# A recommender tower on one core: three of seven fp32 pair products split into rounded parts by GpSimd

## The chip, the cores and the metric

The kernel runs on 1 core of one Trainium2 chip. The metric is the device time of one execution in microseconds (us).

## What is computed

Embeddings of 39 fields (16 numbers each) are gathered for 512 examples. Three cross layers follow, each with 128 outputs per embedding dimension; their sums over the dimension and a dense context go through a small MLP. Cut to what matters:

```
e = stack([tbl_f[ids[:, f]] for f in range(39)], axis=1)        # 512 x 39 x 16
xk = e
for W in (f0, f1, f2):                                          # (39*39, 128), (128*39, 128), (128*39, 128)
    z = einsum('bfd,bgd->bfgd', e, xk).reshape(b, f * g, d)
    xk = einsum('bpd,pm->bmd', z, W); outs.append(xk)
z = concatenate(outs, axis=1).sum(axis=-1)                      # 512 x 384
h = maximum(concatenate([z, dense_ctx], axis=1) @ W_top1 + b_top1, 0)
h = maximum(h @ W_top2 + b_top2, 0)
y = h @ W_top3
```

## The kernel before

**Tiles and steps.** A tile is 8 examples by 16 dimensions, 128 columns; there are 64 tiles, and a step (`GROUPS` = 3 tiles, 384 columns) handles three of them, so there are 22 steps, of which the last has one tile. Steps 0 and 1 stand alone, then a loop runs over pairs of steps, and the last ones are written out again.

**Layer 1 (pair products).** f0 is folded to its symmetric half, so that layer 1 is a sum over 7 chunks of shifted products: VectorE multiplies a repeated copy of x0 by a shifted one (`multiply_pairs`, L599, 117 partitions by 384 columns, into one of three buffers `pairs`), and TensorE multiplies each by its piece of `w0` in fp32 into the bank `x1_ps` (`sum_pairs`, L760; the profile shows one such product as two records). The pair products of step s+1 are made and summed during step s.

**Layer 2 (Y chunks).** x1 is split into a rounded part `x1_hi` (ScalarE, `round_x1`) and the rest `x1_lo` (VectorE, `rest_of_x1`). For each tile TensorE forms 10 Y chunks of 512 columns (the last has 384), each of three matmuls with rounded operands (L774, L775, L776), into five PSUM banks in turn. Y chunks of a step are numbered `at` = 0 to 29, ten a tile. A chunk's bank comes free when it has been weighted by x0: chunks 2, 5 and 8 of a tile by VectorE alone (L635, four multiply-adds from PSUM), the others by ScalarE (L505) into `acc_v`, `acc_g` or `prod`. VectorE adds the products of the chunks 3, 6 and 9 (L642), GpSimd those of 4 and 7 (L420, 128x512). At a tile's end VectorE merges the two sums (`merge`, L649), which waits for GpSimd's sum of chunk 7, and during the next tile's chunks 2 and 3 folds them (L655) and makes X2 (L662). TensorE uses X2 behind chunk 8 (`make_s`, L784).

**What sets the order.** Each engine's program is written out by hand in the order of `at`: `AT_MULTIPLY` says behind which Y chunk VectorE makes which pair product, `AT_SUM` behind which one TensorE sums it, `AT_R0` and `AT_ROWS` place small ones. GpSimd's program has six places a step, ahead of its six sums; there it issues the 8 gathers (L410, indirect DMAs) of the steps s+2 and s+3 (`GATHERS_AT`), in tile 0 two and one. It also copies the row ids of a step (`take_rows`, L396) at the fourth place. SyncE writes the gathered rows to DRAM and loads x0 repeated and shifted, once the last pair product of the step before has been made. All buffers are guarded by counting semaphores.

**Start and end.** Layer 1 of step 0 runs from PSUM, ahead of everything; behind the steps comes layer 3, for which GpSimd makes the rests of w2 (L459, 128x384 into the rounded type), and the MLP.

Of the kernel before, what the change touches and what calls it, by code (L numbers as in the profile page):

```python
# [108 lines left out]
def program(nc, ids, offsets, table, identity, spread, w0_upper, w0_lower, w1, w2, dense, wt1,  # L109
# [4 lines left out]
    with ctx:  # L114
# [276 lines left out]
        def _(gp):  # L391
            def take_rows(s, par, pair):

                wait(gp, gather_done[par], pair * SPT * 16)
                gp.sem_inc(waits_over, 1)
                nc.gpsimd.tensor_copy(rows_now[:, par, :],  # L396
                                      rows_sb[:, bass.ds(s * SPT, SPT)]).then_inc(rows_taken, 1)

# [553 lines left out]
```

## Time and profile before

| | |
|---|---|
| median of 3 runs | 654.81 us (653.75 to 655.09) |
| the profiled execution's own time | 653.43 us |
| its span, first to last instruction | 651.6 us |
| busy share of the span: TensorE, VectorE, ScalarE, GpSimd | 98%, 85%, 83%, 59% |
| mean granted TensorE clock | 0.997 |

The busy time of TensorE is that of pipelined matmuls, so it is read by the distance from start to start. Steps 2 to 19 repeat with the same period; step 9 (273.30 to 300.00 us) stands for them. Its tiles are 8.9 us each.

### The profile page before, as it was taken

Reading aid. Unit: us, or ns where it says so; the run is one execution under the profiler, and the core shown is the slowest. Engines: PE = TensorE matmul, PEld = TensorE weight load, DVE = VectorE, ACT = ScalarE, POOL = GpSimd, SP = SyncE. Lnnn points to the kernel's source line nnn. Section 1 sums busy time; section 2 is a strip of 40 time slices with the busy share of each in tenths; the row PEclk is TensorE's granted clock in tenths of the full one; section 3 lists DMA queues with packets and bytes.
Section 4 is the critical chain, followed back from the end, with each engine's and each line's share of the span. In section 5 each row is a group of like instructions: output and inputs, shape, how many; then the busy total and the mean of one; then the engine's idle time right before and its main releaser. Section 6 shows DMA issues by size and latency. Waiting matters only on the chain.

```text
span 651.6 us, 13225 instructions
## 1 busy us (share of the span) xinstructions
PE 638.3 (98%) x2641; PEld 484.2 (74%) x2641; DVE 554.8 (85%) x1400; ACT 541.2 (83%) x1893; POOL 382.3 (59%) x341
## 2 busy tenths in 40 slices
PE   6889999999999999999999999999999999999998
PEld 6467777777777777777777777777777777786673
DVE  1688998988989889898998988988989889898982
ACT  4188798998988989889899898998988989898861
POOL 6786675565665656665766665566655656333430
PEclk9899999999999999999999999999999999999999
DMA  6173123022130230212202113022130330202100
GB/s 229 18 209 98 37 69 101 11 92 82 23 97 11 91 98 8 96 26 77 99 12 91 44 59 98 12 91 69 35 97 11 92 95 11 95 4 77 57 1 0
DMA packets 29801, 42.75 MB, mean 66 GB/s; under 512 B 16772, under 2 KB 25468, under 8 KB 27313
## 3 DMA queue, kind: packets, MB, share of 16 engines
q1 hardware_dynamic: 24019, 41.18, 19.4%
q0 software_dynamic: 5632, 1.35, 2.4%
q8 instruction: 7, 0.11, 0.1%
q14 instruction: 13, 0.11, 0.0%
q10 hardware_dynamic: 130, 0.00, 0.0%
HBM read 39.23 MB, written 1.91 MB: 63 GB/s over the span
## 4 chain that ended last, share of the span: by engine, by line
PE 91%; DVE 3%; ACT 2%; issue 2%; POOL 1%; DMA 1%; DVEq 0%; ACTq 0%
PE y_ps L775 21%; PE y_ps L774 21%; PE y_ps L776 21%; PE x_ps L760 14%; PE s_ps L784 5%; PE y_ps L861 1%; PE y_ps L860 1%; POOL gathered L445 1%; PE y_ps L862 1%; ACT prod L505 1%; PE y_ps L876 1%; DVE acc_v L642 1%; PE y_ps L867 1%; DVE acc_v L635 1%; DVE pairs L599 1%
## 5 line engine op out<-in xcount | busy, mean ns | idle before, releaser
L505 ACT ACTIVATE prod<-y_ps,x_rows 128x128 f32<-128x128 f32 x1216 | 338.0, 392 | 42.8 <-PE y_ps L776 36.3
L774 PE MATMUL y_ps<-w_hi,x_hi 128*128 128x512 f32 (+1 forms) x640 | 308.1, 481 | 1.8 <-ACT x_hi L478 1.2
L420 POOL TENSOR_TENSOR acc_g<-acc_g,prod 128x512 f32<-128x512 f32 x128 | 174.9, 1366 | 170.9 <-ACT prod L505 169.5
L775 PE MATMUL y_ps<-w_lo,x_hi 128*128 128x512 f32 (+1 forms) x640 | 249.6, 390 | 0.0
L776 PE MATMUL y_ps<-w_hi,x_lo 128*128 128x512 f32 (+1 forms) x640 | 249.1, 389 | 0.0
L635 DVE SCALAR_TENSOR_TENSOR acc_v<-y_ps,x_rows,acc_v 128x128 f32<-128x128 f32 x768 | 215.3, 342 | 4.8 <-PE y_ps L776 2.4
L410 POOL DMA_INDIRECT gathered<-in_table,rows_now x168 | 179.7, 1070 | 54.0 <-issue 31.7
L642 DVE TENSOR_TENSOR acc_v<-acc_v,prod 128x512 f32<-128x512 f32 (+1 forms) x192 | 135.8, 707 | 52.5 <-ACT prod L505 51.7
L774 PEld LDWEIGHTS y_ps<-w_hi,x_hi 128*128 128x128 f32 x640 | 120.3, 188 | 45.6 <-ACT x_hi L478 1.8
L775 PEld LDWEIGHTS y_ps<-w_lo,x_hi 128*128 128x128 f32 x640 | 120.7, 189 | 40.4
L776 PEld LDWEIGHTS y_ps<-w_hi,x_lo 128*128 128x128 f32 x640 | 120.2, 188 | 25.6
L760 PE MATMUL x_ps<-pairs,w 117*128 117x384 f32 (+1 forms) x308 | 121.4, 476 | 1.8 <-DVE pairs L599 1.8
L599 DVE TENSOR_TENSOR pairs<-x_rep,x_shifted 117x384 f32<-117x384 f32 (+1 forms) x147 | 90.9, 618 | 0.3 <-DMA x_shifted<-x_scratch 0.3
L505 ACT ACTIVATE acc_v<-y_ps,x_rows 128x128 f32<-128x128 f32 x256 | 73.4, 383 | 9.6 <-PE y_ps L776 9.6
L505 ACT ACTIVATE acc_g<-y_ps,x_rows 128x128 f32<-128x128 f32 x256 | 74.4, 398 | 0.8 <-PE y_ps L776 0.2
L760 PEld LDWEIGHTS x_ps<-pairs,w 117*128 117x128 f32 x308 | 57.8, 189 | 15.3 <-issue 2.0
L649 DVE TENSOR_TENSOR acc_v<-acc_v,acc_g 128x512 f32<-128x512 f32 x64 | 44.0, 687 | 4.8
L784 PE MATMUL s_ps<-x_diag,x 128*128 128x320 f32 x128 | 45.0, 433 | 0.3 <-DVE x L662 0.3
L484 ACT ACTIVATE S<-s_ps 128x320 f32 (+1 forms) x64 | 29.1, 455 | 12.2 <-PE s_ps L784 9.9
L725 DVE TENSOR_TENSOR s_lo<-S,s_hi 128x512 fp32r<-128x512 f32 x33 | 28.4, 922 | 1.4 <-ACT s_hi L563 1.3
L784 PEld LDWEIGHTS s_ps<-x_diag,x 128*128 128x128 f32 x128 | 24.1, 189 | 7.0 <-DVE x L662 1.1
L655 DVE TENSOR_TENSOR acc_v<-acc_v 128x256 f32<-128x256 f32 x64 | 26.5, 414 | 0.0
(80 smaller groups left out, 285.2 us busy)
## 6 DMA issues: line engine op xcount, KB each, us to landing
x_shifted<-x_scratch SPq DMA_DIRECT2D x20, 1228.5 KB
x_rep<-x_scratch SPq DMA_DIRECT2D x21, 175.5 KB
x_diag<-x_rows SPq DMA_DIRECT2D x176, 7.5 KB
gathered<-in_table,rows_now POOLq DMA_INDIRECT x168
S<-in_w SPq DMA_DIRECT2D x6, 416.0 KB, 7.3
w_raw<-in_w SPq DMA_DIRECT2D x1, 1344.0 KB, 7.1
x_scratch<-gathered SPq DMA_DIRECT2D x21, 58.5 KB
wt_sb<-in_wt SPq DMA_DIRECT2D x1, 768.0 KB
```

The source lines that it names most:

```text
L410: nc.gpsimd.indirect_dma_start(out=gathered[:, par, r * DIM:(r + 1) * DIM], out_offset=None, in_=table, in_offset=bass.IndirectOffsetOnAxi ...
L420: nc.gpsimd.tensor_tensor(acc_g[:, tp, 0:width], acc_g[:, tp, 0:width], prod[:, SLOT[c], 0:width], ALU.add).then_inc(g_op, 1)
L505: last = nc.scalar.activation(into[:, i * CROSS:(i + 1) * CROSS], y_bank(c)[:, i * CROSS:(i + 1) * CROSS], ACT.Copy, scale=x0_rows[:, par, ...
L599: nc.vector.tensor_tensor(pairs[0:rows, buf, 0:width], x0_rep[0:rows, 0:width], shifted, ALU.mult).then_inc(pairs_ready, 1)
L635: nc.vector.scalar_tensor_tensor(lane, y_bank(c)[:, i * CROSS:(i + 1) * CROSS], x0_rows[:, par, t, f:f + 1], lane, ALU.mult, ALU.add).then ...
L642: nc.vector.tensor_tensor(acc_v[:, tp, lanes], acc_v[:, tp, lanes], prod[:, SLOT[c], lanes], ALU.add).then_inc(v_op, 1)
L649: nc.vector.tensor_tensor(acc_v[:, tp, :], acc_v[:, tp, :], acc_g[:, tp, :], ALU.add).then_inc(folded, 1)
L760: mm(out, w0[0:rows, w], pairs[0:rows, buf, 0:width], start=first, stop=final).then_inc(pairs_used, 1)
L774: mm(y, hi, w1_hi[:, w], start=True, stop=False)
L775: mm(y, hi, w1_lo[:, w], start=False, stop=False)
L776: mm(y, lo, w1_hi[:, w], start=False, stop=True).then_inc(y_for_vector if KIND[c] == MULT_V else y_for_scalar, 1)
L784: mm(s_ps[:, 0:SPT * FCOLS], x2[:, tp, :], x0_diag[:, par, t, :], start=True, stop=True).then_inc(s_made, 1)
```

## The change

Of the seven pair products of a step, the chunks 0, 2 and 4 are no longer multiplied by TensorE in fp32. GpSimd rounds the product (`tensor_copy` into `pairs_hi`) and subtracts (`pairs_lo`), `w0` is split once in the same way (by ScalarE and VectorE at the start), and TensorE multiplies hi by hi, hi by the weights' rest, and the product's rest by hi: three matmuls with rounded operands in place of one in fp32. Step 0's own seven products stay in fp32. The pair products and their sums move to other places of the order, at least four Y chunks apart from each other; the row ids are copied by VectorE behind Y chunk 10 instead of by GpSimd. VectorE's wait for a buffer of `pairs` that was split is one for GpSimd's subtract. `ids_sb` and `wt1_context_raw` now share other tensors' space.

```diff
-AT_MULTIPLY = [2, 3, 5, 8, 11, 14, 17]
-AT_SUM = [7, 10, 13, 16, 19, 22, 25]
+SPLIT = [0, 2, 4]
+SPLIT_BUFS = 2
+SPLIT_AT = [(0,), (2,), (4,), (), (), ()]
+SPLIT_AT_FIRST = [(), (), (0,), (2,), (4,), ()]
+AT_ROWS_TAKEN = 10
+AT_MULTIPLY = [1, 2, 3, 8, 11, 14, 16]
+AT_SUM = [9, 10, 14, 15, 19, 20, 25]
 AT_R0 = 29
-AT_MULTIPLY_FIRST = [12, 13, 15, 17, 19, 21, 23]
-AT_SUM_FIRST = [15, 17, 19, 21, 23, 25, 26]
+AT_MULTIPLY_FIRST = [11, 12, 13, 16, 17, 19, 21]
+AT_SUM_FIRST = [18, 19, 20, 21, 24, 25, 28]
...
+            def split_pairs(s, c):
+                width, k = tiles_of(s) * P, SPLIT.index(c)
+                hi = pairs_hi[:, k % SPLIT_BUFS, 0:width]
+                both = pairs[:, c % PAIR_BUFS, 0:width]
+                gp.wait_ge(pairs_ready, s * PAIR_CHUNKS + c + 1)
+                gp.sem_inc(waits_over, 1)
+
+                if k >= SPLIT_BUFS:
+                    gp.wait_ge(pairs_used, s * PAIR_CHUNKS + SPLIT[k - SPLIT_BUFS] + 1)
+                else:
+                    gp.wait_ge(pairs_used, s * PAIR_CHUNKS)
+                gp.sem_inc(waits_over, 1)
+                nc.gpsimd.tensor_copy(hi, both).then_inc(pairs_hi_ready, 1)
+                gp.wait_ge(pairs_hi_ready, splits_to(s, c))
+                nc.gpsimd.tensor_tensor(pairs_lo[:, k % SPLIT_BUFS, 0:width], both, hi,
+                                        ALU.subtract).then_inc(pairs_lo_ready, 1)
+
...
-                                if GATHERS_AT[at][0] == 0:
-                                    take_rows(s + 3, 1 - par, pair + 1 + par)
                                 gather(s + 3, 1 - par, pair + 1 + par, GATHERS_AT[at])
+                            if has(s, 1):
+                                for chunk in split_at[at]:
+                                    split_pairs(s + 1, chunk)
                         add(s, par, t, c)
...
                 if c >= PAIR_BUFS:
-                    dve.wait_ge(pairs_used, s * PAIR_CHUNKS + c - PAIR_BUFS + 1)
...
+                    if c - PAIR_BUFS in SPLIT and not first:
+                        dve.wait_ge(pairs_lo_ready, splits_to(s, c - PAIR_BUFS))
+                    else:
+                        dve.wait_ge(pairs_used, s * PAIR_CHUNKS + c - PAIR_BUFS + 1)
...
+                        if at == AT_ROWS_TAKEN and has(s, 3):
+                            take_rows(s + 3, 1 - par, pair + 1 + par)
                         if has(s, 1):
                             if at in multiplies_at(s):
                                 multiply_pairs(s + 1, 1 - par, multiplies_at(s).index(at))
...
+            dve.wait_ge(rows_known, 1)
+            take_rows(1, 1, 0)
             dve.wait_ge(gather_done[0], SPT * 16)
+            take_rows(2, 0, 1)
...
+                if c in SPLIT and not (isinstance(s, int) and s == 0):
+                    k = SPLIT.index(c)
+                    pe.wait_ge(pairs_lo_ready, splits_to(s, c))
+                    if isinstance(s, int) and s == 1:
+                        pe.wait_ge(w0_lo_ready, 1)
+                    hi = pairs_hi[0:rows, k % SPLIT_BUFS, 0:width]
+                    lo = pairs_lo[0:rows, k % SPLIT_BUFS, 0:width]
+                    mm(out, w0_hi[0:rows, k, :], hi, start=first, stop=False)
+                    mm(out, w0_lo[0:rows, k, :], hi, start=False, stop=False)
+                    mm(out, w0_hi[0:rows, k, :], lo, start=False, stop=final).then_inc(pairs_used, 1)
+                else:
+                    pe.wait_ge(pairs_ready, i + 1)
+                    mm(out, w0[0:rows, w], pairs[0:rows, buf, 0:width], start=first,
+                       stop=final).then_inc(pairs_used, 1)
```

How the order moves. GpSimd's program of before, the first half of a step, up to the middle of tile 1 (`DMA` is a gather, `COPY` the row ids, `acc_g<-acc_g,prod` a sum):

```order
L410 DMA gathered<-in_table,rows_now 117x16 x2
L420 TENSOR_TENSOR acc_g<-acc_g,prod 128x512
L410 DMA gathered<-in_table,rows_now 117x16
L420 TENSOR_TENSOR acc_g<-acc_g,prod 128x512
L410 DMA gathered<-in_table,rows_now 117x16
L420 TENSOR_TENSOR acc_g<-acc_g,prod 128x512
L396 COPY rows_now<-rows_sb 117x8
```

GpSimd's program of the change at the same place (`CAST` is the rounding copy, `pairs_lo` the subtract):

```order
L418 DMA gathered<-in_table,rows_now 117x16 x2
L443 CAST pairs_hi<-pairs 117x384
L445 TENSOR_TENSOR pairs_lo<-pairs,pairs_hi 117x384
L428 TENSOR_TENSOR acc_g<-acc_g,prod 128x512
L418 DMA gathered<-in_table,rows_now 117x16
L443 CAST pairs_hi<-pairs 117x384
L445 TENSOR_TENSOR pairs_lo<-pairs,pairs_hi 117x384
L428 TENSOR_TENSOR acc_g<-acc_g,prod 128x512
L418 DMA gathered<-in_table,rows_now 117x16
L443 CAST pairs_hi<-pairs 117x384
L445 TENSOR_TENSOR pairs_lo<-pairs,pairs_hi 117x384
L428 TENSOR_TENSOR acc_g<-acc_g,prod 128x512
```

Each of the first three sums of a step now stands behind a copy and a subtract; tile 0 has two of these pairs, tile 1 one, and the copy of the row ids is gone.

VectorE's program of before, from a step's start to the end of tile 0 (taken from a step whose pair products are 128 columns wide; in the others they are 384; x4 are the multiply-adds of one Y chunk):

```order
L635 SCALAR_TENSOR_TENSOR acc_v<-y_ps,x_rows,acc_v 128x128 x4
L655 TENSOR_TENSOR acc_v<-acc_v 128x256
L599 TENSOR_TENSOR pairs<-x_rep,x_shifted 117x128
L642 TENSOR_TENSOR acc_v<-acc_v,prod 128x512
L662 TENSOR_TENSOR x<-acc_v 128x128
L599 TENSOR_TENSOR pairs<-x_rep,x_shifted 117x128
L635 SCALAR_TENSOR_TENSOR acc_v<-y_ps,x_rows,acc_v 128x128 x4
L599 TENSOR_TENSOR pairs<-x_rep,x_shifted 117x128
L642 TENSOR_TENSOR acc_v<-acc_v,prod 128x512
L635 SCALAR_TENSOR_TENSOR acc_v<-y_ps,x_rows,acc_v 128x128 x4
L599 TENSOR_TENSOR pairs<-x_rep,x_shifted 117x128
L642 TENSOR_TENSOR acc_v<-acc_v,prod 128x384
```

VectorE's program of the change at the same place:

```order
L635 TENSOR_TENSOR pairs<-x_rep,x_shifted 117x384
L676 SCALAR_TENSOR_TENSOR acc_v<-y_ps,x_rows,acc_v 128x128 x4
L696 TENSOR_TENSOR acc_v<-acc_v 128x256
L635 TENSOR_TENSOR pairs<-x_rep,x_shifted 117x384
L683 TENSOR_TENSOR acc_v<-acc_v,prod 128x512
L703 TENSOR_TENSOR x<-acc_v 128x128
L635 TENSOR_TENSOR pairs<-x_rep,x_shifted 117x384
L676 SCALAR_TENSOR_TENSOR acc_v<-y_ps,x_rows,acc_v 128x128 x4
L683 TENSOR_TENSOR acc_v<-acc_v,prod 128x512
L676 SCALAR_TENSOR_TENSOR acc_v<-y_ps,x_rows,acc_v 128x128 x4
L635 TENSOR_TENSOR pairs<-x_rep,x_shifted 117x384
L683 TENSOR_TENSOR acc_v<-acc_v,prod 128x384
```

Pair product 0 has moved ahead of the first multiply-adds, and pair product 2 from behind the second ones to ahead of them, so that five instructions with two SBUF inputs (L696, L635, L683, L703, L635) stand in a row.

## Rows read from the trace of the kernel before

**Rows 1.** The page: the chain that ended last, share of the span by engine.

```profile
PE 91%; DVE 3%; ACT 2%; issue 2%; POOL 1%; DMA 1%; DVEq 0%; ACTq 0%
```

**Rows 2.** Windows: length, busy us of PE, PEld, DVE, ACT, POOL; PEclk, DMA share.

```profile
273.30:300.00 26.70, 26.70 (x113) 20.66 (x113) 23.72 (x64) 23.81 (x87) 16.68 (x15) 1.00 0.21 62
273.30:282.20 8.90, 8.90 (x40) 7.08 (x40) 8.50 (x25) 8.44 (x32) 6.47 (x6) 1.00 0.03 3
298.00:300.00 2.00, 2.00 (x11) 1.65 (x10) 1.63 (x4) 2.00 (x9) 1.71 (x2) 1.00 0.05 17
```

**Rows 3.** Timeline of TensorE, chunks 7 to 17 of step 9 (start us, duration us).

```profile
278.54 0.40 PE L775 MATMUL y_ps<-w_lo,x_hi 128*128 128x512 f32 x1
...
279.01 0.81 PE L760 MATMUL x_ps<-pairs,w 117*128 117x384 f32 x2
...
279.89 0.40 PE L775 MATMUL y_ps<-w_lo,x_hi 128*128 128x512 f32 x1
...
281.25 0.34 PE L776 MATMUL y_ps<-w_hi,x_lo 128*128 128x384 f32 x1
281.43 0.39 PE L774 MATMUL y_ps<-w_hi,x_hi 128*128 128x512 f32 x1
...
287.94 0.69 PE L774 MATMUL y_ps<-w_hi,x_hi 128*128 128x512 f32 x1
```

**Rows 4.** Timeline of GpSimd, tiles 0 and 1 of step 9 (start us, duration us).

```profile
276.33 1.00 POOL L410 DMA_INDIRECT gathered<-in_table,rows_now  x1 [0.30 <-issue]
...
280.66 1.11 POOL L410 DMA_INDIRECT gathered<-in_table,rows_now  x1 [0.19 <-issue]
281.80 1.29 POOL L420 TENSOR_TENSOR acc_g<-acc_g,prod 128x512 f32<-128x512 f32 x1
...
290.10 1.08 POOL L410 DMA_INDIRECT gathered<-in_table,rows_now  x1 [0.90 <-POOL rows_now L396]
```

**Rows 5.** Timeline of VectorE, tiles 0 and 1 of step 9 (start us, duration us).

```profile
275.54 0.67 DVE L649 TENSOR_TENSOR acc_v<-acc_v,acc_g 128x512 f32<-128x512 f32 x1
276.14 1.12 DVE L635 SCALAR_TENSOR_TENSOR acc_v<-y_ps,x_rows,acc_v 128x128 f32<-128x128 f32 x4
277.18 0.41 DVE L655 TENSOR_TENSOR acc_v<-acc_v 128x256 f32<-128x256 f32 x1
277.51 0.55 DVE L599 TENSOR_TENSOR pairs<-x_rep,x_shifted 117x384 f32<-117x384 f32 x1
277.98 0.68 DVE L642 TENSOR_TENSOR acc_v<-acc_v,prod 128x512 f32<-128x512 f32 x1
278.58 0.28 DVE L662 TENSOR_TENSOR x<-acc_v 128x128 f32<-128x128 f32 x1
...
284.12 0.69 DVE L649 TENSOR_TENSOR acc_v<-acc_v,acc_g 128x512 f32<-128x512 f32 x1
...
285.19 1.12 DVE L635 SCALAR_TENSOR_TENSOR acc_v<-y_ps,x_rows,acc_v 128x128 f32<-128x128 f32 x4
```

**Rows 6.** Timelines of VectorE and GpSimd, steps 9 and 10.

```profile
281.52 1.13 DVE L635 SCALAR_TENSOR_TENSOR acc_v<-y_ps,x_rows,acc_v 128x128 f32<-128x128 f32 x4
282.57 0.95 DVE L599 TENSOR_TENSOR pairs<-x_rep,x_shifted 117x384 f32<-117x384 f32 x1
...
314.36 0.42 DVE L655 TENSOR_TENSOR acc_v<-acc_v 128x256 f32<-128x256 f32 x1
...
315.50 0.55 DVE L599 TENSOR_TENSOR pairs<-x_rep,x_shifted 117x384 f32<-117x384 f32 x1
...
314.49 2.71 POOL L420 TENSOR_TENSOR acc_g<-acc_g,prod 128x512 f32<-128x512 f32 x1 [1.96 <-ACT prod L505]
```

**Rows 7.** All instructions of the lines L459 and L396: count, shortest, median, longest.

```profile
L459 POOL TENSOR_TENSOR w_lo<-w_raw,w_hi x11: 997/1208/1454, 603.8 to 628.5; 128x384 fp32r<-128x384 f32 x11
...
L396 POOL COPY rows_now<-rows_sb x21: 179/182/723, 15.1 to 529.3; 117x8 int32 x16, 117x8 int32<-117x8 int32 x5
```

**Rows 8.** Timeline of VectorE at the start of the kernel.

```profile
16.46 0.56 DVE L699 TENSOR_TENSOR S<-gathered,S 117x384 f32<-117x384 f32 x1 [8.73 <-DMA gathered<-in_table,rows_sb]
```

More of the change, by code:

```diff
@@ L391, in _ @@
         def _(gp):
[L392 to L397, printed above, removed]
             def gather(s, par, pair, which):
@@ L421, in add @@
                                         prod[:, SLOT[c], 0:width], ALU.add).then_inc(g_op, 1)
+            def split_pairs(s, c):
[13 more added lines that the diff above has]
+                                        ALU.subtract).then_inc(pairs_lo_ready, 1)
             def step(s, par, pair):
+                split_at = SPLIT_AT_FIRST if isinstance(s, int) and s == 0 else SPLIT_AT
                 for t in range(tiles_of(s)):
@@ L540, in _ @@
             copy_rows(0, 0, 0)
+            act.wait_ge(w0_ready, 1)
+            nc.scalar.activation(
+                w0_hi[:, :, :], w0[:, :].rearrange("p (c h) -> p c h", h=CROSS)[:, 0:5:2, :],
+                ACT.Copy).then_inc(w0_hi_ready, 1)
             round_x1(0, 0)
@@ L593, in multiply_pairs, with take_rows @@
                     dve.wait_ge(x0_loaded, loads_to(s))
+                first = isinstance(s, int) and s == 0
                 if c >= PAIR_BUFS:
-                    dve.wait_ge(pairs_used, s * PAIR_CHUNKS + c - PAIR_BUFS + 1)
-                else:
-                    wait(dve, pairs_used, (s - 1) * PAIR_CHUNKS + max(
-                        i for i in range(PAIR_CHUNKS) if i % PAIR_BUFS == c) + 1)
+                    if c - PAIR_BUFS in SPLIT and not first:
+                        dve.wait_ge(pairs_lo_ready, splits_to(s, c - PAIR_BUFS))
+                    else:
+                        dve.wait_ge(pairs_used, s * PAIR_CHUNKS + c - PAIR_BUFS + 1)
+                elif not first:
+                    before = max(i for i in range(PAIR_CHUNKS) if i % PAIR_BUFS == c)
+                    if before in SPLIT and not (isinstance(s, int) and s == 1):
+                        dve.wait_ge(pairs_lo_ready, splits_to(s - 1, before))
+                    else:
+                        dve.wait_ge(pairs_used, (s - 1) * PAIR_CHUNKS + before + 1)
                 nc.vector.tensor_tensor(pairs[0:rows, buf, 0:width], x0_rep[0:rows, 0:width],
                                         shifted, ALU.mult).then_inc(pairs_ready, 1)
+            def take_rows(s, par, pair):
+                wait(dve, gather_done[par], pair * SPT * 16)
+                nc.vector.tensor_copy(rows_now[:, par, :],
+                                      rows_sb[:, bass.ds(s * SPT, SPT)]).then_inc(rows_taken, 1)
             def rest_of_x1(s, par):
@@ L710, in _ @@
             sum_x1(0, 0)
-            run_steps(dve, step)
+            dve.wait_ge(w0_hi_ready, 1)
+            nc.vector.tensor_tensor(
+                w0_lo[:, :, :], w0[:, :].rearrange("p (c h) -> p c h", h=CROSS)[:, 0:5:2, :],
+                w0_hi[:, :, :], ALU.subtract).then_inc(w0_lo_ready, 1)
+            run_steps(dve, step, 2)
             fold(TILES - 1, (TILES - 1) % 2)
@@ L758, in sum_pairs @@
                 first, final = c == 0, c == PAIR_CHUNKS - 1
-                pe.wait_ge(pairs_ready, i + 1)
-                mm(out, w0[0:rows, w], pairs[0:rows, buf, 0:width], start=first,
-                   stop=final).then_inc(pairs_used, 1)
+                if c in SPLIT and not (isinstance(s, int) and s == 0):
[8 more added lines that the diff above has]
+                    mm(out, w0_hi[0:rows, k, :], lo, start=False, stop=final).then_inc(pairs_used, 1)
+                else:
+                    pe.wait_ge(pairs_ready, i + 1)
+                    mm(out, w0[0:rows, w], pairs[0:rows, buf, 0:width], start=first,
+                       stop=final).then_inc(pairs_used, 1)
             def y_chunk(s, par, t, c):
```

14 lines of the change are left out of this document (10 added, 4 removed).

## The prediction

> **What bounds the kernel now.** I read the page first, then the busy time of a step, then the timelines of three engines over one step. TensorE makes up 91% of the chain that ended last [rows 1]; in the step from 273.30 to 300.00 us it is busy for all 26.70 us at a granted clock of 1.00, the upper of its two levels (2.4 GHz) [rows 2]. So any work taken from TensorE shortens a step, as long as nobody else becomes late. VectorE is close behind: 8.50 of the 8.90 us of tile 0 [rows 2]. The step repeats with a period of 26.7 us. What matters next is how much later each partner may be before TensorE waits. Y chunk c+5 needs the PSUM bank of chunk c, so VectorE's four multiply-adds of chunk 12 must be through before chunk 17 starts. In this step they end at 286.31 (the second block of four in [rows 5] starts at 285.19 and takes 1.12), and chunk 17 starts at 287.94 [rows 3]: 1.6 us of slack, the figure that the rest turns on.
>
> **TensorE's gain.** From one second product of a Y chunk (L775) to the next it is 0.70 us without a pair product in between: 278.54 to 279.01 is two of its three matmuls, 0.47. With one in between it is 279.89 - 278.54 = 1.35 [rows 3]. An fp32 pair product (two records, 384 columns) thus costs 0.65 us. A rounded matmul of 384 columns costs 281.43 - 281.25 = 0.18 (0.175 over the three of that chunk), so three of them cost 0.525. Each split product saves 0.12 us, three save 0.36 a step, and 20 steps of full width make 7.2 us.
>
> **GpSimd's cost.** Each split adds a copy and a subtract over 384 columns. The subtract is like L459, a subtract of 384 columns into the rounded type: 0.997 us at the least [rows 7]; I take 1.0. No row shows a copy of this size. It lies between 0.18 us (8 columns, the least in [rows 7]) and the 1.0 of the two-input form; with one input read instead of two I take the middle, 0.5. The gap between the copy and the subtract that waits for it is between nothing (280.66 + 1.11 against 281.80) and the 0.90 behind the row-id copy [rows 4]; I take 0.1. Three splits are 4.8 us a step, two of them in tile 0, where GpSimd already has three gathers and two sums. The row-id copy that leaves it stood in tile 1 (0.18 and a gap of 0.90), so it relieves the wrong tile.
>
> **The shared resource.** The rows show that GpSimd's arithmetic and VectorE's instructions with two SBUF inputs never run together. The pair product at 282.57 took 0.95 instead of 0.55, because it began inside the GpSimd sum of 281.80 to 283.09. GpSimd's sum at 314.49 took 2.71 instead of 1.29: it could only begin at 315.93, just before VectorE's pair product of 315.50 to 316.05 ended, so it sat out VectorE's whole run of four, which had begun with the fold of 314.36 [rows 6]. The four multiply-adds from PSUM that started at 281.52, under the same sum, took their usual 1.13 [rows 6]. The Trainium skill, page SBUF — State Buffer, section "SBUF: two separate sides", calls this an exclusive lock of a shared port pair that whoever starts first keeps for the whole instruction. The trace agrees, and shows more: back-to-back VectorE instructions keep it for the whole run. If it went by turns, as I read the rule, GpSimd's subtract would come in after one instruction and VectorE would be late instead: its sum would be +1.5 us a step rather than the +1.4 below.
>
> **Tile 0 of a step, laid out again** with the rows' durations. Start to start on VectorE: fold 0.33, pair product 0.47, sum of a product 0.60, X2 0.20, four multiply-adds 1.04 [rows 5].
> - The merge stays at 275.54. Pair product 0 now follows at 276.14 (at = 1), the multiply-adds of chunk 2 move to 276.6 to 277.7, fold to 277.65 at the earliest, and behind it stand pair 1, the sum of chunk 3, X2 and pair 2 in one run (pair 2 stood behind chunk 5 before).
> - GpSimd ends its two gathers at 277.33 [rows 4], copies from 277.45 to 277.95, and fold waits until then. The run of five takes VectorE to 279.98 and keeps GpSimd out until about 279.85. The subtract ends at 280.85.
> - TensorE, with the product moved from at = 7 to 9, would want it at 280.77: a wait of 0.3.
> - The sum of chunk 4 follows on GpSimd, 280.9 to 282.2; VectorE's sum of chunk 6 waits for it and ends at 282.75, the multiply-adds of chunk 8 at 283.9.
> - GpSimd gathers (282.4 to 283.5) and copies for split 2 (283.6 to 284.1). VectorE's pair 3 and the sum of chunk 9 come next and hold it until 284.85. Subtract to 285.85, sum of chunk 7 to 287.2.
> - The merge needs that sum: 287.3, against 284.12 before [rows 5].
> From the merge to the end of chunk 12's multiply-adds it was 286.31 - 284.12 = 2.2 us; the row-id copy adds 0.15. They end at 289.65. TensorE would be at chunk 17 at 281.30 + 7 x 0.70 + 0.65 + 0.525 + 0.65 = 288.02. **It waits 1.6 us** (the 0.3 above is inside). The subtract of split 4 (289.15 to 290.15) then stands in front of fold, and X2 ends about 291.25, where TensorE with its weight load wants it 0.5 earlier. Sum: 1.6 + 0.5 - 0.36 = +1.75 a step. One thing eases it: GpSimd's last sum hangs on ScalarE alone, and once TensorE stands still in tile 1 the rest of the step lets GpSimd begin its next gathers up to 0.4 us earlier, which gives +1.35. I take +1.4. It is paid in steps 1 to 19: 26.6 us. Step 20 has narrow products and no gathers.
>
> **Start and end, once each.** The row ids' copy now stands ahead of the mask product at 16.46 [rows 8], on the path of the first step: +0.15. GpSimd's first gathers begin up to 1 us earlier, which nobody waits for. In step 0 the last pair product moves from behind Y chunk 26 to behind 28. Before step 1 TensorE then has X2's product and one narrow chunk left, about 1.1 us, and needs rounding, rest and hand-overs, about 0.5 + 0.55 + 0.55: +0.5. Step 0's own splits add about as much again. Rounding w0 on ScalarE and its rest on VectorE lie in gaps of the start and cost nothing; on the path each would cost about 0.5. The context weights that now share r2's space are loaded early and read once. Together +1.0.
>
> **Sum.** 653.4 (the profiled run's own time, 1.8 above its span of 651.6) + 26.6 + 1.0 = 681; the median of the runs is 1.4 above that run: 682.4. I say 682.
>
> **Rivals.**
> - Faster, 648.5 us: GpSimd keeps up. That is 654.8 - 7.2 + 1.0. It needs the merge of tile 0 by 285.7 (288.02 less 2.35); without a single wait for VectorE GpSimd's chain would end at about 284.5. For it: my forecast is 1.6 beyond the limit, and a copy of 0.3 with the earlier start brings 0.6 of it. Against: the wait of 1.4 us in [rows 6] is the same run of instructions. The limit decides.
> - Even, about 655: the merge comes at 286, TensorE waits about 0.3 to 0.4 a step, and gives back what it saved.
> - Much slower, about 700: a copy of 1.0 us, as slow as the subtract. Two in tile 0 put the merge 0.9 later: +2.3 a step, 19 x 2.3 + 1 + 654.8 = 699.5.
> - The loads of x0 come late, since the last pair product of a step would end some us later: the DMA engines are idle again by 298 (a share of 0.05 in [rows 2]) and x0 would be wanted at 302.8, so some 4 us are in hand. Part of the slower case.
> The Trainium skill, page GPSIMD Engine Reference, section "3.1 Elementwise — side-by-side cycle accounting", gives 2.6 cycles an element for two inputs and 1.03 for a short one-input body. By that figure a copy of 384 columns would be an estimated 0.33 us and a start, and the sum +1.2 a step, 679; the subtract of [rows 7] agrees with the first figure.
>
> **How the numbers follow.** Forecast (GpSimd late in tile 0, +12 to +36 us) 0.62; much slower 0.10; even 0.06; faster 0.22. About 0.2% (1.3 us) is what a measurement of this kernel can tell from no change. So slower 0.72, same 0.06, faster 0.22. The range takes in the case of the fast copy and reaches to the slow one: 647 to 699. The likeliest case alone is 667 to 692.
>
> **What would show it.** The profile after: TensorE's busy share under 96% and waits of 1 to 2 us at chunk 17 for VectorE's multiply-adds; merges waiting for GpSimd's sum by 2 us in tile 0 and none in tile 2; GpSimd subtracts of 2 us and more against 1.0; 0.12 saved for each split product; a step of 28.1 us. The forecast is wrong if the copy takes 0.3 and the subtract slips in before fold, so that the merge comes by 285.7, or if a new wait starts at the loads.

## The result and the profile after

The changed kernel took 704.0 us (701.1 to 704.5 in four runs), the kernel before 654.8 us (653.8 to 655.1) on the same chip: a ratio of 1.0748, with a 95% interval of 1.072 to 1.0775. It is 49 us slower; 27 had been forecast, and 704 lies above the range.

The profiled execution took 704.53 us over a span of 702.5. Its page has the chain that ended last (share by engine), and the busy time of the engines in the first section:

```profile
PE 649.2 (92%) x2704; PEld 497.4 (71%) x2704; DVE 631.5 (90%) x1422; ACT 540.8 (77%) x1894; POOL 491.3 (70%) x446
PE 51%; ACT 16%; DVE 15%; issue 13%; DMA 2%; POOL 1%; DVEq 1%; ACTq 0%; SPq 0%; POOLq 0%
```

TensorE is down from 91% of the chain [rows 1] to 51%, and ScalarE and VectorE have taken its place. No one engine sets the pace any longer: they wait for each other. By windows (length; busy us of PE, PEld, DVE, ACT, POOL; granted clock, DMA share, GB/s), two ordinary steps, one at a lower clock, and step 0:

```profile
295.43:324.45 29.02, 26.90 (x115) 20.99 (x115) 27.91 (x65) 23.79 (x87) 22.42 (x20) 1.00 0.19 58
266.40:295.40 29.00, 26.90 (x116) 21.00 (x115) 27.99 (x65) 23.80 (x88) 22.39 (x20) 1.00 0.18 57
149.22:179.34 30.12, 28.24 (x116) 22.45 (x116) 26.58 (x65) 23.66 (x87) 22.03 (x20) 0.94 0.19 58
29.78:63.15 33.37, 28.93 (x112) 21.35 (x113) 27.68 (x61) 22.80 (x85) 23.75 (x21) 0.95 0.57 151
```

A step takes 29.02 us instead of 26.69 [rows 2], VectorE being busy for 27.91 of them. The 50.9 us of the span are: 45.7 in steps 2 to 19 (18 times 2.33; three of them another 1.1 us longer at a granted clock of 0.94, one 0.7 longer at 1.00), 5.0 in step 0, 0.35 each in the steps 1 and 20, and -0.5 ahead of step 0.

Where a step loses them is in the list of waits (engine, what for, whose; us in total, times, longest):

```profile
PE s_ps L845 <- DVE x L703: 40.5, 37, 1.9
```

That is X2, which VectorE makes at L703 (L662 before) and TensorE multiplies at L845 behind chunk 8. TensorE in step 9, tile 0 and then tile 1 (start us, duration us, in brackets the idle time before):

```profile
301.14 0.40 PE L835 MATMUL y_ps<-w_hi,x_hi 128*128 128x512 f32 x1
...
303.72 0.81 PE L845 MATMUL s_ps<-x_diag,x 128*128 128x320 f32 x2 [1.72 <-DVE x L703]
304.12 0.58 PE L835 MATMUL y_ps<-w_hi,x_hi 128*128 128x384 f32 x1
...
304.89 0.34 PE L816 MATMUL x_ps<-pairs_hi,w_hi 117*128 117x384 f32 x1
305.07 0.33 PE L817 MATMUL x_ps<-pairs_hi,w_lo 117*128 117x384 f32 x1
305.24 0.34 PE L818 MATMUL x_ps<-pairs_lo,w_hi 117*128 117x384 f32 x1
305.42 0.40 PE L835 MATMUL y_ps<-w_hi,x_hi 128*128 128x512 f32 x1
...
312.83 0.40 PE L835 MATMUL y_ps<-w_hi,x_hi 128*128 128x512 f32 x1
...
314.10 0.81 PE L845 MATMUL s_ps<-x_diag,x 128*128 128x320 f32 x2 [0.40 <-DVE x L703]
314.50 0.58 PE L835 MATMUL y_ps<-w_hi,x_hi 128*128 128x384 f32 x1
```

From chunk 8's first matmul to chunk 9's it is 304.12 - 301.14 = 2.98 us in tile 0 and 314.50 - 312.83 = 1.67 in tile 1. Without a wait it is 1.00 (experiment 1), so 1.98 and 0.67 are lost. The three rounded matmuls of a pair product take 0.175 each, as forecast.

Why X2 is late stands in the two timelines of tile 0. VectorE:

```profile
298.27 0.55 DVE L635 TENSOR_TENSOR pairs<-x_rep,x_shifted 117x384 f32<-117x384 f32 x1
298.74 1.11 DVE L676 SCALAR_TENSOR_TENSOR acc_v<-y_ps,x_rows,acc_v 128x128 f32<-128x128 f32 x4
299.78 0.72 DVE L696 TENSOR_TENSOR acc_v<-acc_v 128x256 f32<-128x256 f32 x1
300.42 1.37 DVE L635 TENSOR_TENSOR pairs<-x_rep,x_shifted 117x384 f32<-117x384 f32 x1
301.71 1.75 DVE L683 TENSOR_TENSOR acc_v<-acc_v,prod 128x512 f32<-128x512 f32 x1
303.39 0.28 DVE L703 TENSOR_TENSOR x<-acc_v 128x128 f32<-128x128 f32 x1
...
308.77 0.69 DVE L690 TENSOR_TENSOR acc_v<-acc_v,acc_g 128x512 f32<-128x512 f32 x1
```

GpSimd:

```profile
299.69 0.52 POOL L443 CAST pairs_hi<-pairs 117x384 fp32r<-117x384 f32 x1
300.29 1.08 POOL L445 TENSOR_TENSOR pairs_lo<-pairs,pairs_hi 117x384 fp32r<-117x384 f32 x1
301.34 1.58 POOL L428 TENSOR_TENSOR acc_g<-acc_g,prod 128x512 f32<-128x512 f32 x1
```

Read side by side, the two alternate. (Each record of VectorE begins some 0.08 us before the one ahead of it ends; one that has to wait for GpSimd shows it as a longer duration.) The copy starts 0.09 us ahead of the fold, which takes 0.72 instead of 0.41 [rows 5]. The subtract gets in ahead of pair product 1 (1.37 instead of 0.55), and GpSimd's sum of chunk 4 ahead of VectorE's sum of chunk 3 (1.75 instead of 0.68). That is 0.31 + 0.82 + 1.07 = 2.2 us. Pair product 0, now ahead of all this, adds 0.47, and X2 ends 8.24 us after the step's start; before it was 5.56 [rows 5]. GpSimd itself is hardly held up (1.08, 1.58), and the merge at 308.77, 13.34 after the step's start, doesn't wait.

All copies and subtracts (count, shortest, median, longest in ns):

```profile
L443 POOL CAST pairs_hi<-pairs x63: 289/501/1694, 41.3 to 628.4; 117x384 fp32r<-117x384 f32 x60, 117x128 fp32r<-117x128 f32 x3
L445 POOL TENSOR_TENSOR pairs_lo<-pairs,pairs_hi x63: 462/1007/1327, 41.9 to 628.8; 117x384 fp32r<-117x384 f32 x60, 117x128 fp32r<-117x128 f32 x3
```

And the row ids' copy, which now stands ahead of the mask product of [rows 8]:

```profile
16.10 0.17 DVE L640 COPY rows_now<-rows_sb 117x8 int32<-117x8 int32 x1 [7.81 <-DMA gathered<-in_table,rows_sb]
16.18 0.55 DVE L745 TENSOR_TENSOR S<-gathered,S 117x384 f32<-117x384 f32 x1
```

### The profile page after: what moved, and what is told of

Its sections match the earlier page's. It is cut to its first block, busy times and chain, and to the rows that moved or that the text cites. A ratio compares the mean times of both kernels' runs of the same rounds, so it can differ in the third digit from the quotient of the medians.

```text
span 702.5 us, 13606 instructions
## 1 busy us (share of the span) xinstructions
PE 649.2 (92%) x2704; PEld 497.4 (71%) x2704; DVE 631.5 (90%) x1422; ACT 540.8 (77%) x1894; POOL 491.3 (70%) x446
## 4 chain that ended last, share of the span: by engine, by line
PE 51%; ACT 16%; DVE 15%; issue 13%; DMA 2%; POOL 1%; DVEq 1%; ACTq 0%; SPq 0%; POOLq 0%
ACT prod L530 11%; PE y_ps L835 10%; PE y_ps L836 10%; PE y_ps L837 10%; PE x_ps L821 7%; DVE acc_v L683 7%; DVE acc_v L676 5%; PE s_ps L845 4%; ACT acc_v L530 2%; ACT acc_g L530 2%; DVE pairs L635 1%; DVE x L703 1%; DMA x_shifted<-x_scratch 1%; PE x_ps L816 1%; PE x_ps L818 1%
## 5 line engine op out<-in xcount | busy, mean ns | idle before, releaser
L530 ACT ACTIVATE prod<-y_ps,x_rows 128x128 f32<-128x128 f32 x1216 | 333.5, 395 | 49.6 <-PE y_ps L837 39.6
L835 PE MATMUL y_ps<-w_hi,x_hi 128*128 128x512 f32 (+1 forms) x640 | 293.8, 459 | 2.1 <-ACT x_hi L503 1.2
L428 POOL TENSOR_TENSOR acc_g<-acc_g,prod 128x512 f32<-128x512 f32 x128 | 182.6, 1427 | 94.6 <-ACT prod L530 94.1
L418 POOL DMA_INDIRECT gathered<-in_table,rows_now x168 | 192.0, 1143 | 38.3 <-issue 35.2
L683 DVE TENSOR_TENSOR acc_v<-acc_v,prod 128x512 f32<-128x512 f32 (+1 forms) x192 | 181.7, 946 | 25.3 <-ACT prod L530 22.7
L635 DVE TENSOR_TENSOR pairs<-x_rep,x_shifted 117x384 f32<-117x384 f32 (+1 forms) x147 | 97.6, 665 | 0.1
L845 PE MATMUL s_ps<-x_diag,x 128*128 128x320 f32 x128 | 49.4, 468 | 40.5 <-DVE x L703 40.5
L821 PE MATMUL x_ps<-pairs,w 117*128 117x384 f32 (+1 forms) x182 | 72.6, 483 | 0.5 <-DVE pairs L635 0.5
L445 POOL TENSOR_TENSOR pairs_lo<-pairs,pairs_hi 117x384 fp32r<-117x384 f32 (+1 forms) x63 | 63.8, 1013 | 5.4
L845 PEld LDWEIGHTS s_ps<-x_diag,x 128*128 128x128 f32 x128 | 21.3, 189 | 59.4 <-DVE x L703 36.1
L443 POOL CAST pairs_hi<-pairs 117x384 fp32r<-117x384 f32 (+1 forms) x63 | 32.8, 521 | 28.5 <-DVE pairs L635 18.9
L696 DVE TENSOR_TENSOR acc_v<-acc_v 128x256 f32<-128x256 f32 x64 | 47.2, 737 | 0.0
```

Of the source, the lines that this page charges most:

```text
L418: nc.gpsimd.indirect_dma_start(out=gathered[:, par, r * DIM:(r + 1) * DIM], out_offset=None, in_=table, in_offset=bass.IndirectOffsetOnAxi ...
L428: nc.gpsimd.tensor_tensor(acc_g[:, tp, 0:width], acc_g[:, tp, 0:width], prod[:, SLOT[c], 0:width], ALU.add).then_inc(g_op, 1)
L445: nc.gpsimd.tensor_tensor(pairs_lo[:, k % SPLIT_BUFS, 0:width], both, hi, ALU.subtract).then_inc(pairs_lo_ready, 1)
L530: last = nc.scalar.activation(into[:, i * CROSS:(i + 1) * CROSS], y_bank(c)[:, i * CROSS:(i + 1) * CROSS], ACT.Copy, scale=x0_rows[:, par, ...
L635: nc.vector.tensor_tensor(pairs[0:rows, buf, 0:width], x0_rep[0:rows, 0:width], shifted, ALU.mult).then_inc(pairs_ready, 1)
L683: nc.vector.tensor_tensor(acc_v[:, tp, lanes], acc_v[:, tp, lanes], prod[:, SLOT[c], lanes], ALU.add).then_inc(v_op, 1)
```

## The experiments

The theory from these rows: the new cost is GpSimd's arithmetic of split 0 standing between VectorE's instructions on the way to X2, for which TensorE waits. The rivals: the order, the matmuls, GpSimd's time as such (the forecast), the wait at L845 alone, or the other two splits. Experiments 1 to 4 share one chip (before: 653.7 us), 5 to 8 (654.2), 9 and 10 (655.3), and 11 and 12 (656.4), so kernels of different groups are compared by their ratios. Each edit is made to the changed kernel unless another is named; edits are shown in part. X2's end is counted from the step's start and is the mean of steps 2 to 19.

**1. The new order without the splits.**

```diff
-SPLIT = [0, 2, 4]
-SPLIT_AT = [(0,), (2,), (4,), (), (), ()]
+SPLIT = []
+SPLIT_AT = [(), (), (), (), (), ()]
...
```

> No chunk is split: all seven pair products stay in fp32 and GpSimd makes no copy and no subtract; the new places of the pair products and their sums and the row ids on VectorE are kept. Theory (all of the loss comes from GpSimd's splits): within 0.5% of the kernel before, 654 to 657 us, with a step of 26.7 us. Rival (the new order itself makes VectorE late, because pair products 0 and 2 now stand ahead of the multiply-adds of the Y chunks 2 and 5): 665 to 690 us, with TensorE waiting for X2 behind Y chunk 8.

654.13 us, ratio 0.9994 (0.9972 to 1.0016). The step takes 26.75 us and X2 ends 6.03 us after its start. The order and the row ids cost 0.06 us a step, and nothing that can be told in the median. (The profiled execution, 658.85 us, lies above it: its step 1 takes 31.76 us, with 2.58 in one wait for X2.)

**2. The rounded matmuls without GpSimd's work.** GpSimd splits in step 0 alone, and later steps use those values again.

```diff
-                            if has(s, 1):
+                            if isinstance(s, int) and s == 0:
                                 for chunk in split_at[at]:
...
```

> GpSimd splits only the three pair products of step 1; in every later step TensorE multiplies what these buffers still hold, by three rounded matmuls a chunk, and waits for VectorE's pair product alone, so layer 1 of steps 2 to 21 is not the reference's. Theory (the matmuls give what was forecast, 0.12 us a product, and only GpSimd's work costs): 647 to 650 us, a step of 26.34 us. Rival (the three rounded matmuls cost as much as the fp32 one once weights and changes of type are counted): 654 to 657 us, a step of 26.7 us.

653.0 us, 0.998 (0.9959 to 1.0001). The step is 26.40, 0.35 less than in experiment 1: three times 0.12, as forecast. The median is above what was expected, since step 0, which still splits, takes 33.43 us as in the changed kernel.

**3. Fills in place of copy and subtract**, at the same places and with the same waits.

```diff
-                nc.gpsimd.tensor_copy(hi, both).then_inc(pairs_hi_ready, 1)
...
-                nc.gpsimd.tensor_tensor(pairs_lo[:, k % SPLIT_BUFS, 0:width], both, hi,
+                nc.gpsimd.memset(hi.bitcast(f32), 0.03125).then_inc(pairs_hi_ready, 1)
+                nc.gpsimd.memset(
+                    pairs_lo[:, k % SPLIT_BUFS, 0:width].bitcast(mybir.dt.bfloat16),
...
```

> In place of the copy and the subtract GpSimd fills the rounded part and the rest with constants (a fill of 384 fp32 words, and one of 768 half-size words), so layer 1 is not the reference's; it is about as busy as in the changed kernel but reads nothing from SBUF. Theory (the loss is that GpSimd's reading instructions and VectorE's two-input ones shut each other out): the fills stretch nothing, VectorE's L696 and L683 keep more of their usual 0.41 and 0.69 us, and the time falls to 650 to 670 us. Rival (the loss is GpSimd's plain lateness, because it has more to do in tile 0): 695 to 705 us, as the changed kernel.

649.3 us, 0.9923 (0.9896 to 0.995), the step 26.39. GpSimd and VectorE in tile 0, at the place of the two timelines above:

```profile
276.01 0.43 POOL L443 MEMSET pairs_hi<- 117x384 f32 x1
276.37 0.75 POOL L444 MEMSET pairs_lo<- 117x768 bf16 x1
```

```profile
276.10 0.41 DVE L696 TENSOR_TENSOR acc_v<-acc_v 128x256 f32<-128x256 f32 x1
276.43 0.55 DVE L635 TENSOR_TENSOR pairs<-x_rep,x_shifted 117x384 f32<-117x384 f32 x1
276.90 0.68 DVE L683 TENSOR_TENSOR acc_v<-acc_v,prod 128x512 f32<-128x512 f32 x1
```

Fold, pair product and sum run under the fills at their usual length. So it isn't that GpSimd is busy at this place: a fill writes the same buffer, but reads nothing. The Trainium skill, page SBUF — State Buffer, section "SBUF: two separate sides", says that a VectorE instruction with two SBUF inputs takes the shared pair only against a GpSimd operation that reads SBUF. These rows agree.

**4. X2's product one chunk later** (`AT_S` 9 instead of 8). Is the wait at L845 the price, or does VectorE's lateness find another place?

> The changed kernel with X2's product on TensorE (and its copy on ScalarE) behind Y chunk 9 instead of 8. In the changed kernel TensorE waits 1.7 us for X2 in tile 0 and 0.4 in tile 1. Theory (VectorE as a whole is late in tile 0, and X2 is only where it shows first): Y chunk 10 then waits for the multiply-adds of chunk 5, which end 0.25 us before it starts now, so at most 0.25 us a step is won, 699 to 704 us. Rival (X2's place is the trouble): a Y chunk of 0.53 us more to wait behind in each of two tiles, 0.9 us a step, 684 to 688 us.

699.45 us, 1.0679 (1.0635 to 1.0723), the step 28.97. In tile 0 the wait for X2 has shrunk from 1.72 us to 0.68, and another has come right behind it (TensorE in step 9, and the new line in the list of waits):

```profile
302.53 0.81 PE L845 MATMUL s_ps<-x_diag,x 128*128 128x320 f32 x2 [0.68 <-DVE x L703]
304.04 0.50 PE L835 MATMUL y_ps<-w_hi,x_hi 128*128 128x512 f32 x1 [0.70 <-DVE acc_v L676]
```

```profile
PEld y_ps L835 <- DVE acc_v L676: 41.0, 41, 1.2
```

TensorE now waits for X2 and then for a PSUM bank that VectorE's late multiply-adds free. Late is VectorE, and X2 only the first to want it.

**5. Longer fills**, both of 768 half words: 0.75 us each and 1.5 us a split, as long as copy and subtract together. The edit against experiment 3:

```diff
-                nc.gpsimd.memset(hi.bitcast(f32), 0.03125).then_inc(pairs_hi_ready, 1)
+                nc.gpsimd.memset(hi.bitcast(mybir.dt.bfloat16), 0.03125).then_inc(pairs_hi_ready, 1)
```

> As e3_writes_only, but both fills are of 768 half-size words, 0.75 us each in e3_writes_only: 1.50 us a split, as much as the changed kernel's copy and subtract (0.50 + 1.01). Layer 1 is not the reference's. Theory (GpSimd's reading of SBUF is what costs): within 3 us of e3_writes_only, 648 to 653 us. Rival (the 0.33 us that each fill pair of e3_writes_only was shorter kept GpSimd just in time, 0.66 us in tile 0): 665 us or more.

650.76 us, 0.9942 (0.9918 to 0.9965). Sixteen merges wait 25.0 us in total for GpSimd's sum, and the ratio is 0.0019, or 1.2 us, above experiment 3. GpSimd's time as such is nearly free as long as VectorE isn't held up. But the forecast had more than that time in it: GpSimd was to be kept out by VectorE as well, and the merge of tile 0 to come 14.0 us after the step's start, with TensorE waiting if it came later than 12.4 (285.7 less 273.3). Here it comes at 11.9, so the price of a late merge isn't tested by the fills; experiment 12 has one.

**6. Split 0 taken out**, 2 and 4 left where they are (`SPLIT = [2, 4]`, `SPLIT_AT` `(), (2,), (4,)`).

> The changed kernel with the chunks 2 and 4 split at the same places and chunk 0 left in fp32. Theory (most of the loss is one chain: split 0's copy, its subtract and the sum of Y chunk 4 each get in before one of VectorE's fold, pair product 1 and sum of chunk 3, so X2 is 2.2 us late for TensorE in tile 0): the wait for X2 in tile 0 is gone, a step of 26.8 to 27.3 us, 655 to 668 us. Rival (each split costs about its third of the 50 us): 680 to 690 us.

662.12 us, 1.0124 (1.0094 to 1.0154); the step 26.97, X2 at 6.29. TensorE loses some 0.12 us a step at X2, which puts the limit for X2 at about 6.2. Two savings of 0.12 would give 26.51, so 0.46 are lost in all. Most of the rest is ahead of the chunks 17 and 18, behind a merge of tile 0 that waits 1.18 us for GpSimd's sum: the wait that had been forecast is there, and small.

**7. Split 0 alone** (`SPLIT = [0]`, `SPLIT_AT` `(0,), (), ()`).

> The changed kernel with chunk 0 alone split, at its place in tile 0; the chunks 2 and 4 stay in fp32. Theory (the chain behind split 0): X2 ends 8.2 us behind the step's start as in the changed kernel, TensorE loses 1.7 to 2.0 us a step in tile 0, a step of 28.3 to 28.7 us, 683 to 695 us. Rival (a third of the 50 us for each split): 668 to 674 us.

697.17 us, 1.0656 (1.0626 to 1.0686), a little above what was expected; the step 28.59 (every other one 28.9, and four of these 30.4 to 30.7), X2 at 8.3. One split of three brings 43 of the 49 us. The rows of tile 0 read as in the changed kernel: the fold 0.72, pair product 1 1.37, the sum 1.75.

**8. The two splits in tile 1, none in tile 0**, with the old `AT_MULTIPLY` and no split of step 0.

```diff
+SPLIT = [2, 4]
...
+SPLIT_AT = [(), (), (2,), (4,), (), ()]
...
+AT_MULTIPLY = [2, 3, 5, 8, 11, 14, 17]
+AT_SUM = [7, 10, 15, 16, 21, 23, 25]
```

> The pair products at the places of the kernel before, the chunks 2 and 4 split by GpSimd in tile 1, where it idles longest (3.4 us ahead of the sum of Y chunk 14), their sums at 15 and 21, and no split in step 0. Theory (GpSimd's reads cost only where VectorE's two-input instructions are on the way to a wait of TensorE): VectorE's X2 and multiply-adds have 1.6 us and more in hand in tile 1, so TensorE keeps its two savings of 0.12 us a step: 649 to 652 us, a step of 26.45 us. Rival (any split by GpSimd costs more than 0.12 us): 656 to 665 us.

669.7 us, 1.0234 (1.0202 to 1.0265): a miss. The list of waits says why:

```profile
PEld x_ps L816 <- POOL pairs_lo L445: 22.5, 34, 2.1
```

The sums of the split products were placed too early: TensorE waits for the subtract.

**9. The same with three of the sums one chunk later** (`AT_SUM = [7, 10, 16, 17, 22, 23, 25]`).

> e8_two_in_tile_1 with the sums of the pair chunks 2, 3 and 4 one Y chunk later (16, 17, 22). In e8_two_in_tile_1 TensorE waited for GpSimd's subtract at both split products, since the subtract of split 2 ended at 293.2 us and TensorE was ready at 292.8, and the one of split 4 at 299.3 against 299.1; VectorE's merge of tile 1 waited 1.2 us for GpSimd, but TensorE waited for none of it. Theory (those two waits and nothing else cost e8 its gain): a step of 26.45 us, 649 to 652 us. Rival (TensorE is slowed by VectorE's lateness in tile 1 as well): 656 us or more.

660.23 us, 1.008 (1.0054 to 1.0106): better by 9 us and still a miss. Twelve of the steps 2 to 19 take 26.5 to 26.65 us, up to 0.2 less than before; five take 27.36, and step 10 takes 29.04. In a long one TensorE still waits 0.33 us for the subtract, and GpSimd falls behind:

```profile
288.44 1.28 POOL L445 TENSOR_TENSOR pairs_lo<-pairs,pairs_hi 117x384 fp32r<-117x384 f32 x1
289.78 2.85 POOL L428 TENSOR_TENSOR acc_g<-acc_g,prod 128x512 f32<-128x512 f32 x1
```

The sum of chunk 14 takes 2.85 us instead of 1.3. In most steps the two splits in tile 1 thus pay a little; the long ones take more than that back, over steps 2 to 19 together 4.3 us against the kernel before. Another 2.4 us are in step 1, where VectorE waits 2.5 us for the load of the shifted x0 (0.3 before). Whether better places would leave a gain wasn't tried.

**10. No split of step 0**, the changed kernel otherwise.

```diff
-                            if has(s, 1):
+                            if has(s, 1) and not (isinstance(s, int) and s == 0):
...
```

> The changed kernel without the three splits of step 0, so that step 1's pair products are all fp32; every other step as in the changed kernel. Theory (step 0's splits alone make that step 5.0 us longer than before: 33.4 against 28.3 us): step 0 is 28.5 us, 698 to 700 us in all. Rival (the lateness is there anyway, from the later last sum and the step's start): 702 to 704 us.

700.7 us (698.2 to 703.5), 1.0691 (1.0642 to 1.074). Step 0 takes 28.00 instead of 33.37 us and step 1 0.4 more; the median is 3.3 lower (3.7 by the ratios), and the profiled execution has four steps at a clock of 0.94 instead of three. In the changed kernel's step 0 TensorE waits 1.28 us for X2, 0.55 for a pair product and 1.77 for a subtract, and the granted clock of that step is 0.95 against 1.00 in experiment 10.

**11. Split 0 alone, pair product 0 behind the fold.** Experiment 7 with one line changed, so that the copy can't be ready before the fold starts. Pair product 1 now follows X2, and pair product 2 the multiply-adds of chunk 5:

```diff
-AT_MULTIPLY = [1, 2, 3, 8, 11, 14, 16]
+AT_MULTIPLY = [2, 3, 5, 8, 11, 14, 16]
```

> Split 0 alone again, but VectorE now makes pair product 0 behind the fold instead of ahead of the multiply-adds of chunk 2, so that GpSimd's copy can't be ready before the fold starts. Pair product 1 then follows X2 and pair product 2 the multiply-adds of chunk 5. My theory: what cost 2 us a step was that the copy came in just ahead of the fold and that each later GpSimd instruction came in ahead of one more VectorE instruction. Here the run fold, pair product 0, sum of chunk 3, X2, pair product 1 starts without a stall and goes through; X2 ends 5.6 to 6.1 us after the step's start, TensorE doesn't wait for it in tile 0, the step takes 26.5 to 26.8 us, and the median is 650 to 658. Rival: GpSimd gets its turn after every VectorE instruction in any case, so the copy comes in behind the sum of chunk 3: X2 at about 6.1, the step at most 0.3 longer, 652 to 660, and the copy starts before X2 in the rows. Other rival: any split in tile 0's first half costs 2 us whatever stands in front: 685 to 698.

666.33 us, 1.0147 (1.0101 to 1.0192): 31 us less than experiment 7, though above what was expected. X2 ends 5.6 us after the start, 2.7 earlier. Of these 0.47 are the pair product that no longer stands ahead of the multiply-adds, which was nearly free in experiment 1; the rest is the stretching that is gone. From step 2 on TensorE doesn't wait for X2 in tile 0. VectorE and GpSimd:

```profile
283.53 0.41 DVE L696 TENSOR_TENSOR acc_v<-acc_v 128x256 f32<-128x256 f32 x1
283.86 0.55 DVE L635 TENSOR_TENSOR pairs<-x_rep,x_shifted 117x384 f32<-117x384 f32 x1
284.33 0.68 DVE L683 TENSOR_TENSOR acc_v<-acc_v,prod 128x512 f32<-128x512 f32 x1
284.93 0.28 DVE L703 TENSOR_TENSOR x<-acc_v 128x128 f32<-128x128 f32 x1
285.13 0.54 DVE L635 TENSOR_TENSOR pairs<-x_rep,x_shifted 117x384 f32<-117x384 f32 x1
```

```profile
284.67 1.37 POOL L443 CAST pairs_hi<-pairs 117x384 fp32r<-117x384 f32 x1 [0.99 <-DVE pairs L635]
286.13 1.00 POOL L445 TENSOR_TENSOR pairs_lo<-pairs,pairs_hi 117x384 fp32r<-117x384 f32 x1
```

The copy is issued at 284.67 and takes 1.37 instead of 0.50: it sits out the sum, X2 and pair product 1, none of which is stretched. A strict change of turns is out. The step takes 27.2 us rather than 26.5 to 26.8. Against 26.63 (experiment 1 less one saving) it loses about 0.2 at the product of split 0, whose subtract now ends 7.5 us after the start, 0.2 at the chunks 17 and 18, for which VectorE's multiply-adds come late, and 0.2 at X2 of tile 1.

**12. All three splits with those places.**

> The changed kernel with all three splits, and the same new places of the first three pair products (2, 3, 5 instead of 1, 2, 3). My theory: this is the order of events that the prediction had laid out (VectorE's run keeps GpSimd out, GpSimd is late). The copy starts about 5.9 us after the step's start, the subtract ends at 7.5, and the sum of chunk 7 and the merge come at about 13.4. Without the wait for X2 TensorE is 2 us further and waits about 1 us for the banks of tile 1; the wait for X2 in tile 1 (0.66) stays. 26.75 - 0.36 + 1.0 + 0.66 = 28.05 a step: 675 to 686. Rival: the late GpSimd costs no more than it did with fills (merge waiting, 651 us) and the step is 26.4 to 27.0: 652 to 662. Other rival: nothing gained over the change, 698 to 705.

691.06 us, 1.0534 (1.0485 to 1.0582), 5 above what was expected and 13 less than the changed kernel; the step 28.32, X2 at 5.8. Step 9 begins at 289.38. GpSimd's copy and its sum of chunk 7, VectorE's merge, and TensorE in tile 1:

```profile
294.68 1.38 POOL L443 CAST pairs_hi<-pairs 117x384 fp32r<-117x384 f32 x1 [0.99 <-DVE pairs L635]
...
301.93 1.60 POOL L428 TENSOR_TENSOR acc_g<-acc_g,prod 128x512 f32<-128x512 f32 x1
```

```profile
303.57 0.69 DVE L690 TENSOR_TENSOR acc_v<-acc_v,acc_g 128x512 f32<-128x512 f32 x1 [1.19 <-POOL acc_g L428]
```

```profile
305.89 0.50 PE L835 MATMUL y_ps<-w_hi,x_hi 128*128 128x512 f32 x1 [1.04 <-DVE acc_v L676]
```

This is, in the main, the step that the prediction had laid out: GpSimd kept out by a run, the merge 14.2 us after the start (forecast 14.0) waiting for GpSimd, TensorE at chunk 17 waiting for VectorE's multiply-adds behind it (1.04, forecast 1.6), the step 28.3 (forecast 28.1). It takes pair product 0 behind the fold to see it. The parts don't all agree: some 0.6 are lost at the split products of the chunks 0 and 2, and nothing at X2 of tile 1, where 0.5 had been forecast.

No version was found that is faster than the kernel before and still makes its rests anew in each step.

## Why the prediction was wrong

**TensorE's gain** was right: 0.175 us a matmul, 0.35 a step between experiments 1 and 2.

**GpSimd's cost** was right: copy 0.50 (0.5 taken, a guess: the middle of 0.18 and 1.0 is 0.59), subtract 1.0, and 0.08 between them (0.1). So were the row ids' copy at the start (0.08 us rather than 0.15) and the loads of x0, for which nobody waits.

**The shared resource is the step that failed**, in the sentence "back-to-back VectorE instructions keep it for the whole run" and its use in tile 0. The exclusion was right, the right of way was not: in tile 0 the subtract came in ahead of pair product 1 and the sum of chunk 4 ahead of VectorE's sum. The layout itself had the copy end at 277.95 with the fold waiting for it, and then gave VectorE the run of five. One thing that decides is whether VectorE has just been held up. The trace of the changed kernel has 74 places at which a VectorE instruction with two SBUF inputs took at least 0.25 us longer than its shortest and GpSimd's next copy, subtract or sum had been issued when it ended; in all 74 GpSimd came next. A run that starts unhindered can keep GpSimd out, as in [rows 6] and in the steady steps of experiments 11 and 12.

But it doesn't always. The trace of the kernel before had the counterexample to the prediction's sentence. In layer 3 VectorE makes rests (L725) back to back at 0.68 us each, and the one at 610.00 is the last of four that nobody held up:

```profile
610.00 0.68 DVE L725 TENSOR_TENSOR s_lo<-S,s_hi 128x512 fp32r<-128x512 f32 x1
```

```profile
610.30 1.25 POOL L459 TENSOR_TENSOR w_lo<-w_raw,w_hi 128x384 fp32r<-128x384 f32 x1 [2.58 <-ACT w_hi L549]
```

```profile
610.78 1.32 DVE L725 TENSOR_TENSOR s_lo<-S,s_hi 128x512 fp32r<-128x512 f32 x1
```

GpSimd's subtract came in between two of them, here and at all nine such places of that stretch. Step 1 of the changed kernel shows the same with the instructions in question, VectorE and GpSimd:

```profile
66.57 0.41 DVE L696 TENSOR_TENSOR acc_v<-acc_v 128x256 f32<-128x256 f32 x1
66.90 1.38 DVE L635 TENSOR_TENSOR pairs<-x_rep,x_shifted 117x384 f32<-117x384 f32 x1
```

```profile
66.59 1.28 POOL L445 TENSOR_TENSOR pairs_lo<-pairs,pairs_hi 117x384 fp32r<-117x384 f32 x1
```

The fold has its usual 0.41, and the subtract still gets in ahead of pair product 1. The rule was read from the one sum at 314.49 [rows 6], which was one of several cases, and I took it for all.

**Who is late** therefore came out the wrong way round: VectorE by 2.2 us, and not GpSimd. The reading of the Trainium skill's rule that the prediction named beside its own (page SBUF — State Buffer, section "SBUF: two separate sides"), a lock for one instruction each, had the right engine late, but was given no chance of its own; its +1.5 us a step was too low against 2.33, since it let in the subtract alone and not the sum of chunk 4 behind it.

**Where TensorE waits** followed from it. The sum asked about X2 only in tile 1 (0.5; measured 0.67) and in tile 0 only about the banks. X2 in tile 0 ended 5.56 us after the start before, and the limit is about 6.2: 0.6 us of slack against the 1.6 that I had called the figure that the rest turns on. It was overrun by 2. Even the prediction's own layout, with the fold at 277.95, has X2 end about 6.3 us after the start, at the limit; the question wasn't asked. (The wait of 0.3 us given for the product of split 0 doesn't follow either: 280.85 against 280.77 is 0.08.) With rows: 26.75 (experiment 1) + 1.98 + 0.67 - 0.36 = 29.04, measured 29.02. The wait at chunk 17, the merges that wait and the subtracts of 2 us, which were to show the forecast, are all absent; TensorE's busy share of 92% fits both.

**Step 0** was priced at 1.0 with the row ids and is 5.0 us: its own splits bring three waits of TensorE and a lower clock, and without them it takes 28.0 (experiment 10).

**The size**: 18 steps at +2.33 instead of +1.4 are 17 us of the difference, step 0 is 4, and the four longer steps are another 4. Step 1, forecast at +1.4 and measured at +0.35, takes 1 back. Why the clock falls in three steps isn't known, and the forecast had no term for it. The much slower rival had the size (700) but another cause, a copy of 1.0 us, which took 0.5.

What stays open: what decides which of the two engines goes next. Behind a VectorE instruction that was held up it was GpSimd each time in the changed kernel; behind one that wasn't, the runs show both, and not the rule. It wasn't tried to round on ScalarE and leave GpSimd the subtract alone.

## What to carry to other kernels

Arithmetic moved to GpSimd was paid here less in GpSimd's idle time than in VectorE's instructions with two SBUF inputs: ask which of these lie between it and the next thing that TensorE wants, and what each has to spare, not only the tightest buffer. Try to keep the first GpSimd instruction of a chain from getting in just ahead of such a run; moving the pair products to that end was worth 1.4 us a step here (28.6 to 27.2, experiments 7 and 11). A rule read from one row of a trace wants a search for rows that go the other way. In none of the kernels tried did the matmul saving of 0.12 us pay as a whole for a split of 1.6 us on that engine.
